# Keys' projection in three fp32r passes, rounding on GpSimd, and the start of the quantised attention reordered

## The diff under test

In the stage of the keys, context and weights are split into upper and lower fp32r parts (ScalarE and GpSimd for the context, once for each block; VectorE for the weights, once), and each fp32 matmul becomes three fp32r ones; the bias is a fp32r matmul over 128 rows, of which 3 hold numbers. The multiplication by the reciprocal scale moves to GpSimd, which writes fp16 numbers so small (scale times 2^24) that fp16's own step is the rounding; VectorE's rounding is gone, and its rescaling runs one block later. A piece of -1 is stored to DRAM in ten DMAs.
In the attention, the GpSimd and VectorE memsets that cleared strips of the keys' operand to -1 are gone; six DMAs bring two rows each from DRAM, and TensorE waits for them at the first B step. The first queries are loaded ahead of the keys, and the first loads no longer wait for a strip. The four instructions that prepare the projection (with their wait for its weights) stand behind VectorE's maxima loop. Several semaphores are shared by name between stages; that changes no order.

```diff
+        b_3 = sb("b_3", [128, 2 * D], F32R)
+        ones = sb("ones", [128, 128], F32R)
+        wp = sb("wp", [128, 2, KC, 2 * D], F32R)
+        cp = sb("cp", [128, 2, 2, KC, QC * CH], F32R)
         kv = sb("kv", [CH, 2, QC, 2 * D], F32)
         am = sb("am", [CH, QC * H2], F32)
-        sc = sb("sc", [CH, QC * H2], F32)
-        rs = sb("rs", [CH, QC * H2], F32)
+        sc = sb("sc", [CH, 2, QC * H2], F32)
+        rs = sb("rs", [CH, 2, QC * H2], F32)
+        k16 = sb("k16", [CH, 2, QC * D], FP16)
...
+        minus = sb("minus", [2, HALFK // 10], F32)
...
+            sp.wait_ge(sig["lin_bias"].sem, sig["lin_bias"].at(1))
+            for j in range(10):
+                n = HALFK // 10
+                sp.dma_start(dram["minus"][:, j * n:(j + 1) * n], minus[:, :]).then_inc(minus_stored.sem, 16)
...
             link = lambda ins: core.dve.link(dve, ins)
+            dve.memset(minus[:, :], -1.0).then_inc(sig["lin_bias"].sem, 1)
+            dve.memset(b_3[:, :].bitcast(F32), 0.0).then_inc(sig["lin_bias"].sem, 1)
+            dve.memset(ones[:, :].bitcast(F32), 1.0).then_inc(sig["lin_bias"].sem, 1)
+            link(dve.memset(core.vmax[:, :], 0.0))
             dve.wait_ge(sig["lin_w"].sem, sig["lin_w"].at(32))
-            split3_rows(core, dve, b_3[:, :], bias[:, :], b_h[:, :], core.pick[0:3, :])
-            dve.memset(core.vmax[:, :], 0.0).then_inc(sig["lin_bias"].sem, 1)
-            dve.memset(ones[:, :], 1.0).then_inc(sig["lin_bias"].sem, 1)
+            link(dve.tensor_copy(wp[:, 0, :, :], w[:, :, :]))
+            dve.tensor_tensor(wp[:, 1, :, :], w[:, :, :], wp[:, 0, :, :].bitcast(F32), ALU.subtract)\
+               .then_inc(sig["lin_bias"].sem, 1)
+            split3_rows(core, dve, b_h[:, :], bias[:, :], b_h[:, :], core.pick[0:3, :])
+            dve.tensor_copy(b_3[0:3, :], b_h[:, :]).then_inc(sig["lin_bias"].sem, 1)
...
             queries.biased(dve)
             queries.quantised(dve)
+
+            def quantised(q):
+                dve.wait_ge(sig["kv_rounded"].sem, sig["kv_rounded"].at(q + 1))
+                if q >= 2:
+                    dve.wait_ge(sig["turned"].sem, sig["turned"].at(q - 1))
+                dve.tensor_tensor(heads(kq[:, q % 2, :]), heads(k16[:, q % 2, :]), spread(sc[:, q % 2, :], 2, HD2), ALU.mult)\
+                   .then_inc(sig["kv_quantised"].sem, 1)
+
...
                 link(dve.tensor_reduce(am[:, :], k4.rearrange("p c (n d) -> p c n d", d=HD2), AX.X, ALU.max,
                                        apply_absolute_value=True))
-                link(dve.tensor_scalar(sc[:, :], am[:, :], INV127, 1e-8, ALU.mult, ALU.max))
-                link(dve.reciprocal(rs[:, :], sc[:, :]))
-                if q >= 2:
-                    dve.wait_ge(sig["kv_turned"].sem, sig["kv_turned"].at(q - 1))
-                k_q = kq[:, q % 2, :]
-                k4h = k4.rearrange("p c (n d) -> p c n d", d=HD2)
-                for c in range(QC):
-                    ins = dve.tensor_tensor(heads(k_q)[:, c * H2:(c + 1) * H2, :], k4h[:, c, :, :],
-                                            spread(rs[:, c * H2:(c + 1) * H2], 2, HD2), ALU.mult)
-                link(ins)
-                link(dve.tensor_scalar(k_q, k_q, ROUND, ROUND, ALU.add, ALU.subtract))
-                dve.tensor_tensor(heads(k_q), heads(k_q), spread(sc[:, :], 2, HD2), ALU.mult)\
-                   .then_inc(sig["kv_quantised"].sem, 1)
-
+                link(dve.tensor_scalar(sc[:, q % 2, :], am[:, :], INV127 * 2.0 ** 24, 1e-8 * 2.0 ** 24, ALU.mult, ALU.max))
+                dve.reciprocal(rs[:, q % 2, :], sc[:, q % 2, :]).then_inc(sig["kv_scaled"].sem, 1)
+                if q >= 1:
+                    quantised(q - 1)
                 link(dve.tensor_reduce(va[:, :], kv[:, q % 2, :, D:2 * D].rearrange("p c d -> p d c"), AX.X, ALU.max,
...
             keys_lo(dve, NG - 2)
             keys_lo(dve, NG - 1)
 
+        @block.gpsimd
+        def _(pool):
+            def context_lo(q):
+                if q < NG:
+                    pool.wait_ge(sig["kv_c_hi"].sem, sig["kv_c_hi"].at(q + 1))
+                    pool.tensor_tensor(cp[:, q % 2, 1, :, :], core.cT[:, :, q * QC * CH:(q + 1) * QC * CH],
+                                       cp[:, q % 2, 0, :, :].bitcast(F32), ALU.subtract).then_inc(sig["kv_c_lo"].sem, 1)
+
+            context_lo(0)
+            context_lo(1)
+            for q in range(NG):
+                context_lo(q + 2)
+                pool.wait_ge(sig["kv_scaled"].sem, sig["kv_scaled"].at(q + 1))
+                if q >= 2:
+                    pool.wait_ge(sig["kv_quantised"].sem, sig["kv_quantised"].at(q - 1))
+                scale = spread(rs[:, q % 2, :].rearrange("p (c n) -> p c n", c=QC), 3, HD2)
+                pool.tensor_tensor(k16[:, q % 2, :].rearrange("p (c n d) -> p c n d", c=QC, d=HD2),
+                                   kv[:, q % 2, :, 0:D].rearrange("p c (n d) -> p c n d", d=HD2), scale, ALU.mult)\
+                    .then_inc(sig["kv_rounded"].sem, 1)
...
+            def context_hi(q):
+                if q < NG:
+                    if q >= 2:
+                        act.wait_ge(sig["made"].sem, sig["made"].at(QC * (q - 1)))
+                    act.activation(cp[:, q % 2, 0, :, :], core.cT[:, :, q * QC * CH:(q + 1) * QC * CH], ACT.Copy)\
+                       .then_inc(sig["kv_c_hi"].sem, 1)
...
+                    act.wait_ge(sig["kv_rounded"].sem, sig["kv_rounded"].at(q - 1))
...
             def make(q):
+                pe.wait_ge(sig["kv_c_lo"].sem, sig["kv_c_lo"].at(q + 1))
                 for c in range(QC):
                     n = q * QC + c
...
-                        pe.matmul(ps[0:CH, n % 2, :], core.cT[:, k, n * CH:(n + 1) * CH], w[:, k, :],
-                                  start=(k == 0), stop=False)
+                        for x, y in PASSES:
+                            pe.matmul(ps[0:CH, n % 2, :], cp[:, q % 2, x, k, c * CH:(c + 1) * CH], wp[:, y, k, :],
+                                      start=(k == 0 and (x, y) == PASSES[0]), stop=False)
...
-                      .then_inc(sig["kv_made"].sem, 1)
+                      .then_inc(sig["made"].sem, 1)
...
+            sp.wait_ge(sem["qa_const"], 2)
+            load_queries(core, sp, 0)
             for h in range(KBUF):
-                sp.wait_ge(sem["qa_cleared"], 2 * h + 1)
-                if h == 0:
-                    sp.wait_ge(sem["qa_const"], 1)
                 for j in range(2):
                     load_keys(core, sp, h, j)
                 if h == 0:
-                    load_queries(core, sp, 0)
                     load_queries(core, sp, 1)
                     values(0)
+                for par in range(2):
+                    p = 64 * par + PART
+                    sp.dma_start(kop[p:p + 2, h, :].bitcast(F32), dram["minus"]).then_inc(sem["qa_minus"], 16)
+            sp.wait_ge(sem["qa_const"], QBUF)
             for h in range(2, QBUF):
...
-            for n in range(KBUF):
-                for p in (32, 96):
-                    if (n, p) == (0, 96):
-                        continue
-                    pool.memset(kop[p:p + 32, n, :].bitcast(F32), -1.0).then_inc(sem["qa_cleared"], 1)
-                    done += 1
-                    pool.wait_ge(sem["qa_cleared"], done)
...
 
             def group(h, k):
+                if h == 0 and k == 0:
+                    pe.wait_ge(sem["qa_minus"], 32 * KBUF)
...
         def _(dve):
-            dve.memset(kop[96:128, 0, :].bitcast(F32), -1.0).then_inc(sem["qa_const"], 1)
...
-            dve.wait_ge(sem["qa_wp"], 32)
-            split3_rows(core, dve, core.bp_3[:, :], core.bp[:, :], core.bp_h[:, :], core.pick[0:3, :])
-            core.dve.link(dve, dve.memset(core.ones_p[:, :], 1.0))
-            core.dve.link(dve, dve.memset(core.oT[:, :, :], 0.0))
...
+            dve.wait_ge(sem["qa_wp"], 32)
+            split3_rows(core, dve, core.bp_3[:, :], core.bp[:, :], core.bp_h[:, :], core.pick[0:3, :])
+            core.dve.link(dve, dve.memset(core.ones_p[:, :], 1.0))
+            core.dve.link(dve, dve.memset(core.oT[:, :, :], 0.0))
...
+        dram["minus"] = nc.dram_tensor("minus_dram", (2, HALFK), F32, kind="Internal").ap()
```

More of the change, by code:

```diff
@@ L606, in stage_keys @@
     NG = KEYS // (QC * CH)
-    names = ("lin_w", "lin_bias", "kv_made", "kv_copied", "kv_quantised", "kv_turned", "kv_hi", "kv_lo", "kv_v_read")
+    names = ("lin_w", "lin_bias", "made", "copied", "kv_quantised", "turned", "kv_hi", "kv_lo", "kv_v_read",
+             "kv_c_hi", "kv_c_lo", "kv_scaled", "kv_rounded")
     sig = {n: signal(core, n) for n in names}
@@ L610, in stage_keys @@
     stored_k = [signal(core, f"k_stored{j}") for j in range(2)]
+    minus_stored = signal(core, "stored_once")
     with ExitStack() as st:
@@ L642, in keys_hi @@
         def keys_hi(act, q):
-            act.wait_ge(sig["kv_turned"].sem, sig["kv_turned"].at(q + 1))
+            act.wait_ge(sig["turned"].sem, sig["turned"].at(q + 1))
             if q >= 2:
@@ L671, in _ @@
```

(67 more changed lines are left out.)

24 lines of the change are left out of this document (11 added, 13 removed).

## The program it belongs to

```python
def _L2_xattn_ref(x, cond, Wq, bq, Wkv, bkv, Wp, bp):
    ...
    q = (x @ Wq + bq).reshape(1, B * N, H, hd)          # H = 16, hd = 16
    kv = (cond @ Wkv + bkv).reshape(1, -1, 2, H, hd)    # 12000 keys
    ...
    q = _fq_sym(q * scale, axis=-1)    # round(x / s) * s, s = max|x| / 127 over the axis
    k = _fq_sym(k, axis=-1)
    v = _fq_sym(v, axis=2)             # one scale for a column over all keys
    attn = jax.nn.softmax(jnp.einsum('bhqd,bhkd->bhqk', q, k), axis=-1)
    attn = _fq_unsigned(attn, axis=-1) # steps of rowmax / 255
    out = jnp.einsum('bhqk,bhkd->bhqd', attn, v)
    return out @ Wp + bp
```

## Baseline

| what | number |
| --- | --- |
| time, median of 3 runs | 3091.7 us (3090.56 to 3095.54) |
| the profiled execution: time, span | 3089.78 us, 3088.0 us |
| TensorE, VectorE, ScalarE, GpSimd busy | 82%, 63%, 42%, 31% |
| keys' stage, one block, VectorE: maxima 1.22, scale 0.20, reciprocal 0.55, four multiplications 1.43, rounding 0.69, rescaling 1.23, value maxima 1.91 + 0.43, lower part 1.20 | 8.86 us |
| keys' stage, one block, ScalarE: four copies of 0.60, upper part 1.00 | 3.4 us |
| GpSimd elsewhere: 128 x 500 subtraction to fp32r; 125 x 768 scaling to fp16 | 1166 ns; 1828 ns |
| stretch 498 to 735 us (keys) | TensorE busy 237.00 us, clock 1.00 |
| stretch 800 to 850 us (start of the attention) | TensorE and VectorE busy 0.00 us, DMA share 0.87, 118 GB/s |
| stretch 850 to 930 us | TensorE busy 71.64 us, VectorE 73.95 us, clock 0.50 |

### Its profile

How to read it: one execution, slowest core, us unless ns; L and a number is a source line. 1 busy time by engine, 2 the same in 40 slices (tenths; PEclk the granted TensorE clock), 3 DMA queues, 4 the chain that set the end, 5 groups by cost and what they waited for, 6 DMA issues and landing times. The chain is left out here.

```text
span 3088.0 us, 40493 instructions
## 1 busy us (share of the span) xinstructions
PE 2535.3 (82%) x14841; PEld 1516.6 (49%) x14841; DVE 1940.6 (63%) x3398; ACT 1307.9 (42%) x1830; POOL 957.1 (31%) x630
## 2 busy tenths in 40 slices
PE   3454798995089999999999996558998899989869
PEld 1222583432044444444444432337777677777747
DVE  1131446887198888888888871467667666766633
ACT  0010121332007777777777775134444444444301
POOL 0000000001307676776776774013312321231100
PEclk9666898997559999999999998779999999999979
DMA  5313221544803334334243211110000000000012
GB/s 224 102 58 107 66 85 43 164 154 144 112 11 51 59 49 65 55 61 60 42 71 57 33 37 51 36 35 17 22 18 10 17 22 12 10 22 12 12 46 74
DMA packets 199758, 179.55 MB, mean 58 GB/s; under 512 B 109528, under 2 KB 185863, under 8 KB 196250
## 3 DMA queue, kind: packets, MB, share of 16 engines
q1 hardware_dynamic: 199578, 177.27, 24.5%
HBM read 134.29 MB, written 42.37 MB: 57 GB/s over the span
## 5 line engine op out<-in xcount | busy, mean ns | idle before, releaser
L1218 DVE TENSOR_REDUCE qa_rmax<-qa_pa 128x1 f32<-128x500 f32 x1344 | 822.8, 671 | 130.3 <-PE qa_pa L1117 127.9
L1258 ACT ACTIVATE qa_e<-qa_pb,qa_lnb 125x896 f32<-125x896 f32 x768 | 731.5, 1005 | 228.1 <-PE qa_pb L1147 226.7
L1087 POOL CAST qa_r<-qa_e 125x1792 f16<-125x1792 f32 x384 | 646.4, 1687 | 383.6 <-ACT qa_e L1258 382.3
L1117 PE MATMUL qa_pa<-k_operand,q_operand 48*128 48x500 f32 x1536 | 536.0, 457 | 132.8 <-DVE qa_rmax L1218 65.2
L1117 PEld LDWEIGHTS qa_pa<-k_operand,q_operand 48*128 48x128 f32 x1536 | 258.6, 195 | 436.6 <-DVE qa_rmax L1218 362.1
L1147 PE MATMUL qa_pb<-q_operand,k_operand 50*125 50x448 f32 x1536 | 399.4, 407 | 4.0 <-ACT qa_e L1258 3.8
L1159 PE MATMUL qa_pv<-qa_e,qa_ones 125*32 125x448 f32 x3072 | 369.0, 552 | 1.3 <-POOL qa_r L1087 1.3
L1575 PE MATMUL ga_ps<-ga_w,ga_ctp 128*125 128x512 f32 x1152 | 300.9, 407 | 12.7 <-DVE ga_ctp L1702 11.5
L1550 POOL TENSOR_TENSOR ga_rstd<-ga_var,halfneg 125x4 f32<-125x4 f32 x96 | 96.6, 1007 | 606.0 <-DVE ga_var L1756 606.0
L1575 PEld LDWEIGHTS ga_ps<-ga_w,ga_ctp 128*125 128x125 f32 x1152 | 209.9, 190 | 64.5 <-issue 19.0
L1147 PEld LDWEIGHTS qa_pb<-q_operand,k_operand 50*125 50x125 f32 x1536 | 192.7, 183 | 40.0 <-ACT qa_e L1258 25.4
(11 more groups left out here) (371 smaller groups left out, 3204.7 us busy)
## 6 DMA issues: line engine op xcount, KB each, us to landing
k_operand<-k_dram SPq DMA_DIRECT2D x192, 187.5 KB, 7.0
k_dram<-kv_kT SPq DMA_DIRECT2D x96, 250.0 KB, 3.1
ctxT<-in_ctxT SPq DMA_DIRECT2D x16, 750.0 KB, 14.1
m0cN<-in_ctx SPq DMA_DIRECT2D x8, 1500.0 KB
m1cN<-in_ctx SPq DMA_DIRECT2D x8, 1500.0 KB
v_dram<-kv_kv SPq DMA_DIRECT2D x24, 500.0 KB
qa_vst<-v_dram SPq DMA_DIRECT2D x16, 750.0 KB
ga_ct<-in_ctxT SPq DMA_DIRECT2D x32, 375.0 KB, 3.2
```

What stands on the lines that cost most here:

```text
L1087: pool.tensor_copy(r[:, at:at + 4, :], e[:, at:at + 4, :]).then_inc(sem["qa_rounded"], 1)
L1117: last = pe.matmul(pa[:, SLOTS[n % 3], 0:SEG], qop[p:p + PART, hd % QBUF, at:at + 128], kop[p:p + PART, hd % KBUF, u * SEG:(u + 1) * SEG], ...
L1218: dve.tensor_reduce(rmax[:, h // 2 % 2, t, col:col + 1], pa[:, SLOTS[n % 3], 0:SEG], AX.X, ALU.max)\
L1258: act.activation(e[:, at:at + 2, :], pb[0:CH, bank:bank + 2, 0:TQ], ACT.Exp, bias=lnb[0:CH, :])\
```

## A guess before measuring

TensorE was taken to stay the limit in the keys' stage. That stage's 52 us (54 less about 2) and the attention's 72 us sum to 124 us less, so 2968 us, between 2948 and 2993.

## Timing with the edit

Change in run time: -3.7%.

The changed kernel takes 2977.9 us (median of 4 runs, 2976.6 to 2980.4) against 3091.1 us before: ratio 0.9628, 95% interval 0.9613 to 0.9644, which is 113 us less. The forecast was 2968 us.

A forecast was written before the change was run, and what follows sets the result against it.

The forecast's parts named there:

- the wait for the projection's bias: Attention's start: VectorE's wait, queued behind all key loads, costs nothing once behind the maxima loop; 66 us gained.
- the keys' stage: Keys' stage: blocks fall from 9.88 to about 7.6 us; 54 us less, minus about 2, so 52 us.
- TensorE stays the limit, 7.6 us a block: Keys' stage: VectorE at about 6.9 us, GpSimd 4.8 and ScalarE 4.4 all fit below TensorE's 7.6 us a block.
- splitting the weights: Start of the keys' stage: splitting the weights first costs about 2 us.
- The attention brought 66 us, not 72: Attention's start: removed bias wait plus earlier first maxima, less late keys and maxima row, net about 72 us gained.
- an earlier start of the scores: Attention's start: key loads begin some 10 us earlier and queries come first, so first maxima come 10 to 13 us sooner.
- late keys and a late row of maxima: Attention's start: next head's keys may land late and the row of maxima may wait for the queue; 4 to 8 us back.
- The feared clock: Keys' stage: waits drop TensorE's clock to 0.5, blocks exceed 13 us, kernel about 3105 us; chance of slower 0.03.

## Looking back

### Why the prediction was right, and where it was 10 us off

**Main cause: the wait for the projection's bias.** VectorE works its list in order; ahead of its maxima loop stood a wait for the projection's weights and bias, whose loads were queued behind all the key loads. TensorE had made its first score tiles at 790.2 us and stood until 856.6. The forecast was that behind the loop this wait costs nothing, 66 us. That was right: with the wait put back alone, the kernel took 3049.3 us, 71 us more than the changed kernel. The first step on the second scores came 63.5 us later; the other 7 us arose behind it, in stages with the same code, and are not explained.

**Second cause: the keys' stage, 43 us.** The forecast was 52. With the old keys' stage alone put back the kernel took 3020.7 us, 43 us more than the changed kernel. That the two parts, 71 + 43 = 114 us, come so near the measured 113 is partly chance, because of those 7 us. The two traces alone divide the gain as 43.6 us up to the attention's start, 66.2 us from there to the second scores, and 1.9 us behind them.

Both halves of the keys' change were needed. The profile before had TensorE busy 237.00 of 237 us, so moving the rounding alone had no wait to remove on TensorE's path (this was not run). With the three passes and the rounding still on VectorE, the kernel took 3022.3 us, no better than the old stage: VectorE, 8.7 us of work a block before, became the limit at 9.72 us a block.

**"TensorE stays the limit, 7.6 us a block" is the step that failed.** TensorE's side was right: 1.69 us a chunk (forecast 1.7), and 7.3 us in the blocks that ran undisturbed. VectorE's was not. Its instructions were added up as if each ran alone, 6.9 us (by the table, 8.86 less the 2.12 that left is 6.74). But the scale of 64 numbers, 0.20 us alone, took 1.31 us in the median and up to 2.12, until GpSimd's subtraction of the context had ended. VectorE had no gap from 552 to 692 us, and each block from the seventh on, but for the last, was 6.44 to 6.47 us plus what the scale took: VectorE, not TensorE, set the pace there. The mean block was 7.90 us (511.43 to 693.16 us, 23 blocks), which is 7 us over 24 blocks. With the subtraction cut to 8 columns (the rest of the context's lower part left zero) the scale took 0.20 us everywhere, and the kernel 2973.5 us. So this wait explains about 4 of the 10 us by the time, which is within the drift between builds (the same stage ended up to 8 us apart in builds that share its code), and 5.5 us by the start of the attention; from the seventh block on the blocks fell from 132.5 to 127.8 us in all, against 124.4 at TensorE's pace. The rest of that stage's excess over TensorE's pace stays open. One block is told by the trace: at 545.65 us a copy had waited for a value store issued at 536.24, with the store of the queries (3.3 us to issue) behind it in the queue, and that block took 10.7 us.

Part of the small error is luck: 7.6 us was too high for TensorE too. At its own 7.3 us a block the forecast would have been 24 x 2.56 = 61 us for this stage in place of 54, and further from the measured 43.

The Trainium skill states this in "SBUF — State Buffer", section "Who interferes with whom": VectorE and GpSimd share a port pair, and a VectorE instruction with two SBUF inputs, or one such as `tensor_scalar` in its two-port mode, excludes a GpSimd instruction that reads SBUF, in whichever order they start; a `tensor_reduce` never contends. The trace agrees as far as it goes (no row tells the mode): the scale waited as a `tensor_scalar` and, in the variant with two inputs (median 1.37 us), just as well; the reduction of 1024 numbers took 1.21 us with the subtraction running beside it; and GpSimd's multiplication took 2.79 us where VectorE's two-input rescaling had started 0.17 us earlier, but 1.94 us in the first block, where no rescaling ran.

**The start of the stage was mis-sized too.** About 2 us were allowed for splitting the weights. The projection's first matmul came 5.4 us later, 1.4 of them from the stages ahead, so 4 us. The cast of the weights, 128 x 1024 numbers, took 2.48 us, from 486.91 to 489.39 us, and GpSimd's first two subtractions ran from 484.30 to 488.84 beside it. With that subtraction cut to 8 columns the cast took 0.69 us. So 1.8 of the 4 us were the same meeting of VectorE and GpSimd.

**The attention brought 66 us, not 72.** The forecast added 10 to 13 us for an earlier start of the scores and took 4 to 8 us back for late keys and a late row of maxima. The earlier start was more than that: the first score tile came 14.3 us after the attention's start instead of 31.5, 17 us sooner. What was mis-sized is the part given back: 5 us of waits for keys and 9.5 us before the second scores (65 + 17 - 5 - 9.5 is 67.5, against 66.2 measured). With the strips and the load order of before put back alone, first scores came 17.9 us later and the second scores only 1.9 us later, counted from the attention's start. So nearly all of the earlier start was given back. The strips, though a visible part of the change, were no large part of the gain here; that kernel's full time, 2990.9 us, also holds a start of the attention that is 7.7 us later, though the code ahead of it is the same.

The traces point to where a good part of it went: into the transfers that replaced the memsets. The second scores need the row of maxima; its transfer stood in the program behind a wait for a row of value scales, and that row landed 29.8 us after its issue, but 21.5 us with the strips cleared by memsets again and 22.5 us before the change. In the changed kernel the DMA share fell to 0.10 at 800 us, yet two or three packets were in flight until 807. In the kernel before and with the memsets back, 16 or more were in flight until less than 2 us before that row landed. What the loads of the changed kernel have and the others lack is the rows of -1: twelve packets of 24,000 bytes, which went two at a time and took 25 us in all. They fit a tail of about 7 us on the queue, with the small rows landing behind it. With the transfer of the maxima issued ahead of the wait for the value scales, at 805.4 us, it still took 9 us to land, in the same kind of tail, and the wait fell from 9.49 to 4.83 us, not to zero. The order of the loads differs too, and a kernel with the new order but without the long rows was not run: that the rows make the tail, and what the second scores would gain without it, is not shown.

**The feared clock came for 3.4 us only.** The way to a slower kernel was a keys' stage broken by waits, at 1.2 GHz. TensorE was busy 179.5 of 188 us there and its granted clock was 0.99; it fell to 0.50 once, at 546.6 us, after TensorE's longest wait (2.74 us). In the kernel with the rounding still on VectorE it fell seven times, and the mean from 512 to 735 us was 0.94.

### What to carry to other kernels

Look in each in-order engine for a wait that is early in its list and late in its need; here one of 66 us stood in front of a loop that did not need it. When work moves to GpSimd, don't only add up each engine's instructions: a short VectorE instruction can take as long as the GpSimd one beside it, and where VectorE is nearly full that sets the pace. A stage that is filled by one long queue of loads ends when the queue is drained, and starting its first consumer earlier buys only what the queue lets through. Where a memset is replaced by a transfer of few long rows, look in the trace for packets that stay in flight after the others are done, and for a small transfer that stands behind them.

### What the runs showed of the hardware that was not expected

- Two-input and one-input forms of the same 64-number instruction waited alike for GpSimd (medians 1.37 and 1.31 us, 0.20 alone).
- A small transfer of two rows took 9 us to land when it was issued behind the key and query loads (805.4 to 814.5 us), though the DMA share was by then 0.24 and then 0.06, and 2.6 us when it was issued after they had landed. Where twelve packets of 24,000 bytes, two in flight at a time, stood in the queue too, a row of 1 KB took 29.8 us from issue to landing, against 21.5 and 22.5 us in the kernels without them.
- The keys' stage after the change no longer repeats from build to build: with the same code it let the attention start at 715.1, 715.7, 722.9 and 722.8 us in four builds, where the old stage, limited by TensorE alone, ran its blocks at 9.88 us within 0.02 from the fourth on. There is one trace of each build, and what makes them differ is not shown. An effect under 8 us has to be read from the stage's own trace here, not from the total.
- TensorE's clock was 0.50 through the first scores and well into the second: before, second scores began at 921.4 us and the clock was 0.50 until 932 and 1.00 from 934 us on; after, they began at 811.6 us and it was 0.50 until 823 and 1.00 from there on. First scores had run for 65 us ahead of that point before, and had begun 82 us ahead of it after.
